# Half of a router's token choice moved into attention, the other half set beside the gather

## The edit

The choice is split by pairs. For pairs 0 to 15 its steps are spread over attention's steps 21 to 33, on VectorE, GpSimd, ScalarE and TensorE; for pairs 16 to 31 they run in the routing block on VectorE while TensorE gathers the first half. The gather uses three sets of PSUM banks instead of two, and the angles a bank of their own that ScalarE copies out. The last pair's normalisation goes from GpSimd to VectorE, the filler matmuls at the end of attention are placed anew and those of routing ahead of the gather are gone. The gates themselves are computed later, beside the gather. Several tiles share memory across the blocks.

```diff
+class Selection:
...
+    def negated(self, eng):
+        return eng.tensor_scalar(self.rows, self.exps, -1.0, -1.0, ALU.mult, ALU.add)
...
+    def top(self, eng, k):
+        return eng.max(self.best[:, k * 8:(k + 1) * 8], self.rows[:, k * T:(k + 1) * T])
...
+class Shared:
+    def __init__(self, nc, ctx):
+        self.patch_cols = ctx.enter_context(nc.sbuf_tensor("patch_cols", [P, 4 * KC * P], F32R))
+        self.raw_cols = ctx.enter_context(nc.sbuf_tensor("raw_cols", [P, 2 * KC * P], F32))
+        self.row_tiles = ctx.enter_context(nc.sbuf_tensor("row_tiles", [P, 3 * D], F32))
+        self.chosen = self.patch_cols[:, :].bitcast(F32)
...
+    def choose(self, eng, consts, part):
+        n = PAIRS * E // 4
+        return eng.tensor_tensor(view(self.patch_cols, 0, TOK, part * n * PS, [[PS, n], [1, PS]]),
+                                 view(self.code_cols, 0, TOK, part * n, [[1, n], [0, PS]]),
+                                 view(consts, 0, TOK, C_SLOT, [[0, n], [1, PS]]), ALU.is_equal)
...
-        patches = [sb(f"patches{j}", KC * P) for j in range(2)]
-        patch_parts = [parts(f"patch{j}", KC * P) for j in range(2)]
-        h_tile = [sb(f"h_tile{j}", D) for j in range(3)]
+        patches = [shared.raw_cols[:, j * KC * P:(j + 1) * KC * P] for j in range(2)]
+        patch_parts = [[shared.patch_cols[:, (2 * j + k) * KC * P:(2 * j + k + 1) * KC * P] for k in range(2)]
+                       for j in range(2)]
+        h_tile = [shared.row_tiles[:, j * D:(j + 1) * D] for j in range(3)]
+        pick = shared.picks[0]
...
+        FIRST_HALF, CHOSEN = 22, PAIRS
+        HALF = PAIRS // 2
+        row_bank = p_av[:, DC * TOK:DC * TOK + TOK]
...
+            def turn_logits():
+                wait(pe, act_lg, HALF)
+                wait(pe, dve_attn, FIRST_HALF - 2)
+                nc.tensor.transpose(row_bank, logits[0:TOK, 0:P], ident_tok).then_inc(pe_rows, 1)
+
+            def turn_codes():
+                wait(pe, act_pT, 2 * PAIRS)
+                wait(pe, pool_code, 1)
+                nc.tensor.transpose(p_t1[0:TOK, 0:P], pick.code, ident).then_inc(pe_codeT, 1)
+
             def second_rows(t):
-                wait(pe, pool_xn2, t + 1)
+                wait(pe, pool_xn2, min(t + 1, PAIRS - 1))
+                wait(pe, dve_xn2, t + 2 - PAIRS)
...
+                if t == PAIRS + 2:
+                    keep_clock_up(nc, consts, p_s, 4)
+                if t == PAIRS + 3:
+                    keep_clock_up(nc, consts, p_s, 1)
                 if exists(t - 3, PAIRS):
                     second_rows(t - 3)
+                if t == PAIRS + 2:
+                    keep_clock_up(nc, consts, p_s, 2)
+                if t == FIRST_HALF - 1:
+                    turn_logits()
                 if exists(t - 1, PAIRS):
                     inverse_sums(t - 1)
                     attend(t - 1)
-                if PAIRS < t < PAIRS + 3:
+                if t == CHOSEN:
+                    turn_codes()
+                if t == PAIRS + 1:
                     keep_clock_up(nc, consts, p_s, 4)
...
+                if t == FIRST_HALF:
+                    wait(act, pe_rows, 1)
...
+                    nc.scalar.activation(pick.exps, row_bank, ACT.Exp, scale=-1.0).then_inc(act_rows, 1)
...
+                if t == CHOSEN:
+                    wait(act, pe_codeT, 1)
+                    nc.scalar.copy(shared.code_cols[0:TOK, 0:P], p_t1[0:TOK, 0:P]).then_inc(act_codes, 1)
...
+                if t == CHOSEN - 5:
+                    wait(dve, pool_neg, 1)
+                    for k in range(IMGS):
+                        pick.top(nc.vector, k).then_inc(dve_top, 1)
+                if t == CHOSEN - 4:
+                    wait(dve, dve_top, IMGS)
+                    pick.above_cut(nc.vector).then_inc(dve_cut, 1)
+                    pick.at_cut(nc.vector).then_inc(dve_cut, 1)
+                if t == CHOSEN - 3:
+                    wait(dve, dve_cut, 2)
+                    pick.count(nc.vector).then_inc(dve_count, 1)
...
+                    for k in range(IMGS):
+                        pick.rank_ties(nc.vector, k).then_inc(dve_rank, 1)
+                if t == CHOSEN - 2:
+                    wait(dve, dve_rank, IMGS)
+                    wait(dve, pool_room, 1)
+                    pick.fitting(nc.vector).then_inc(dve_fit, 1)
+                if t == CHOSEN - 1:
+                    wait(dve, pool_taken, 2)
+                    for k in range(IMGS):
+                        pick.order_taken(nc.vector, k).then_inc(dve_order, 1)
...
+                    if u == PAIRS - 1:
+                        wait(dve, pool_rstd2, PAIRS)
+                        nc.vector.tensor_scalar(xn2_all[0:TOK, u * D:(u + 1) * D], h_all[0:TOK, u * D:(u + 1) * D],
+                                                moments2[0:TOK, 0:1], rstd2[0:TOK, 0:1], ALU.subtract, ALU.mult
+                                                ).then_inc(dve_xn2, 1)
...
+                if t == CHOSEN:
+                    wait(dve, act_codes, 1)
+                    shared.choose(nc.vector, consts, 0).then_inc(dve_chosen, 1)
+                if t == CHOSEN + 1:
+                    shared.choose(nc.vector, consts, 1).then_inc(dve_chosen, 1)
...
+                if t == FIRST_HALF + 1:
+                    nc.gpsimd.memset(pick.zeros, 0.0).then_inc(pool_zero, 1)
+                    wait(pool, act_rows, 1)
+                    pick.negated(nc.gpsimd).then_inc(pool_neg, 1)
+                if t == CHOSEN - 3:
+                    wait(pool, dve_count, 1)
+                    pick.room_left(nc.gpsimd).then_inc(pool_room, 1)
+                if t == CHOSEN - 2:
+                    wait(pool, dve_fit, 1)
+                    pick.fitting_ties(nc.gpsimd).then_inc(pool_taken, 1)
+                    wait(pool, pool_taken, 1)
+                    pick.all_taken(nc.gpsimd).then_inc(pool_taken, 1)
+                if t == CHOSEN - 1:
+                    wait(pool, dve_order, IMGS)
+                    pick.codes(nc.gpsimd).then_inc(pool_code, 1)
...
-            keep_clock_up(nc, consts, banks[0][0], 12)
-            pe.wait_ge(r_gate, 1)
-            for h in range(HALVES):
-                last = nc.tensor.transpose(p_rows[:, h * TOK:(h + 1) * TOK],
-                                           gates[0:TOK, h * HALF * E:(h + 1) * HALF * E], ident[0:TOK, 0:TOK])
-            last.then_inc(r_rowsT, 1)
-            keep_clock_up(nc, consts, banks[0][0], 20)
-            pe.wait_ge(r_code, 1)
-            for h in range(HALVES):
-                last = nc.tensor.transpose(p_cols[0:TOK, h * P:(h + 1) * P],
-                                           code_rows[:, h * TOK:(h + 1) * TOK], ident)
-            last.then_inc(r_codeT, 1)
-            keep_clock_up(nc, consts, banks[0][0], 6)
 
             def gather(q):
 
-                pe.wait_ge(r_chosen, q // (NQ // PARTS) + 1)
-                wait(pe, g_dve, (q - 1) * (DC + 1))
+                wait(pe, r_chosen, max(0, q // (NQ // 4) - 1))
+                wait(pe, a_angle, q)
+                nc.tensor.matmul(p_angle[:, 0:QC], consts[0:TOK, C_ROT:C_ROT + P],
+                                 chosen[0:TOK, q * QC:(q + 1) * QC], start=True, stop=True).then_inc(g_angle, 1)
+                wait(pe, g_dve, (q - 2) * DC)
                 for n in range(QUAD):
                     for c in range(DC):
                         row = (q * QUAD + n) * D + c * P
-                        nc.tensor.matmul(banks[q % 2][c][:, n * E * PS:(n + 1) * E * PS],
-                                         xn2_all[0:TOK, row:row + P],
-                                         chosen[0:TOK, q * QC + n * E * PS:q * QC + (n + 1) * E * PS],
-                                         start=True, stop=True)
-                nc.tensor.matmul(banks[q % 2][DC][:, 0:QC], consts[0:TOK, C_ROT:C_ROT + P],
-                                 chosen[0:TOK, q * QC:(q + 1) * QC], start=True, stop=True).then_inc(g_mm, 1)
-
-            for q in range(NQ):
+                        last = nc.tensor.matmul(banks[q % 3][c][:, n * E * PS:(n + 1) * E * PS],
+                                                xn2_all[0:TOK, row:row + P],
+                                                chosen[0:TOK, q * QC + n * E * PS:q * QC + (n + 1) * E * PS],
+                                                start=True, stop=True)
+                last.then_inc(g_mm, 1)
+
+            nc.tensor.transpose(p_turn[:, 0:TOK], logits[0:TOK, P:2 * P], ident[0:TOK, 0:TOK]).then_inc(r_rowsT, 1)
+            gather(0)
+            gather(1)
+            pe.wait_ge(r_code, 1)
+            nc.tensor.transpose(p_turn[0:TOK, P:2 * P], pick.code, ident).then_inc(r_codeT, 1)
+            for q in range(2, NQ):
                 gather(q)
 
-            keep_clock_up(nc, consts, p_rows, 8)
+            keep_clock_up(nc, consts, p_turn, 8)
...
-            nc.scalar.activation(gates[0:TOK, :], logits[0:TOK, :], ACT.Exp, scale=-1.0).then_inc(r_exp, 1)
```

(191 more changed lines are left out.)

37 lines of the change are left out of this document (5 added, 32 removed).

## What the kernel has to compute

```python
h = patches(x) @ W_tok + b_tok                            # 64 x 49 x 256
h = h + attention(layernorm(h))                           # 16 heads of 16, causal, rotary
X = layernorm(h)
gate = sigmoid(X @ Wr.T)                                  # one value per token and expert
vals, idx = top_k(gate.transpose(0, 2, 1), 6)             # 6 tokens per image and expert
Xg = take(X, idx)                                         # gathered rows
Q, K, V = split(Xg @ Wqkv)                                # per expert, rotary by idx
out = softmax(masked(Q @ K.T)) @ V * vals
h = h + scatter_add(out @ Wo, idx)
```

## The kernel as it stood

| | |
|---|---|
| median of 3 executions | 428.55 us (427.1 to 428.83) |
| the profiled execution | 428.21 us, span of the profile 426.4 us |
| TensorE busy | 391.4 us (92%) |
| VectorE, GpSimd, ScalarE busy | 316.3, 259.5, 205.0 us |
| attention's last copy of `logits` | starts at 299.13 us, takes 0.17 us |
| routing, up to the first gather | 299.3 to 312.57 us |
| the eight gather turns | 312.57 to 332.13 us |
| mean granted TensorE clock, 294 to 301 and 301 to 315 us | 0.81 and 0.85 of full speed |

### One profiled run, no edit

The page is one execution under the profiler, slowest core; times in us unless marked ns, Lnnn a source line. Parts: engine busy times, 40 slices in busy tenths (PEclk is TensorE's granted clock), DMA queues, the critical chain, the costliest instruction groups (busy, mean ns, idle before and its releaser), DMA issues. The chain is left out here.

```text
span 426.4 us, 12193 instructions
## 1 busy us (share of the span) xinstructions
PE 391.4 (92%) x4556; PEld 339.1 (80%) x4556; DVE 316.3 (74%) x731; ACT 205.0 (48%) x525; POOL 259.5 (61%) x233
## 2 busy tenths in 40 slices
PE   7878997899999999999999898997999889999896
PEld 4867886788888998798798677776988788997674
DVE  4656868888888888888888887893586586867264
ACT  4527355355455544544544544552113447665553
POOL 7886586888889888888875746635042364541000
PEclk8989999999999999999999999999699999999999
DMA  8831330121022113011000000000300312200044
GB/s 238 293 116 46 101 97 7 40 62 50 20 72 62 50 51 86 18 50 51 15 14 9 4 2 2 3 3 2 100 0 2 100 37 84 66 14 1 2 151 152
DMA packets 11987, 24.20 MB, mean 57 GB/s; under 512 B 1483, under 2 KB 6283, under 8 KB 11931
## 3 DMA queue, kind: packets, MB, share of 16 engines
q1 hardware_dynamic: 11931, 23.43, 17.9%
HBM read 17.00 MB, written 3.21 MB: 47 GB/s over the span
## 5 line engine op out<-in xcount | busy, mean ns | idle before, releaser
L633 ACT COPY probsT<-p_pT 128x392 f32<-128x392 f32 x64 | 28.0, 488 | 72.1 <-PE p_pT L380 72.1
L839 POOL TENSOR_TENSOR patch_lo<-patches,patch_hi 128x768 fp32r<-128x768 f32 x19 | 36.3, 1913 | 14.9 <-ACT patch_hi L572 14.8
L909 POOL TENSOR_TENSOR small<-small 98x1 f32<-98x1 f32 x32 | 18.0, 563 | 41.3 <-DVE small L811 41.3
L912 POOL TENSOR_SCALAR xn_all<-h_all,small 98x256 f32<-98x256 f32 x32 | 39.3, 1227 | 3.3
L764 DVE TENSOR_REDUCE row_max<-p_s 128x16 f32<-128x784 f32 x32 | 31.1, 972 | 12.8 <-PE p_s L360 12.7
L380 PE MATMUL p_pT<-consts,probs 128*128 128x128 f32 x256 | 34.9, 279 | 3.0 <-issue 3.0
L380 PEld LDWEIGHTS p_pT<-consts,probs 128*128 128x128 f32 x256 | 27.4, 141 | 12.5 <-issue 12.4
L642 ACT ACTIVATE probs<-scores 128x392 f32<-128x392 f32 x64 | 30.9, 532 | 9.4 <-DVE scores L769 9.4
L769 DVE TENSOR_TENSOR scores<-p_s,row_max 128x392 f32<-128x392 f32 x64 | 33.2, 561 | 1.1
L868 POOL TENSOR_SCALAR xn<-h_tile,small 128x256 f32<-128x256 f32 x26 | 32.2, 1237 | 2.7
L389 PE MATMUL p_mix<-w_proj,attnT 128*98 128x256 f32 x128 | 33.0, 380 | 0.5 <-DVE attnT L829 0.5
(11 more groups left out here) (205 smaller groups left out, 1118.1 us busy)
## 6 DMA issues: line engine op xcount, KB each, us to landing
patches<-in_patchesT SPq DMA_DIRECT2D x22, 384.0 KB, 8.8
out_rows<-final SPq DMA_DIRECT2D x8, 392.0 KB
w_e<-in_L_ffn_Wqkv SPq DMA_DIRECT2D x8, 384.0 KB, 3.2
k_blocks<-in_patchesT SPq DMA_DIRECT2D x4, 384.0 KB, 7.4
h_all<-h_tile SPq DMA_DIRECT2D x13, 98.0 KB
wo_e<-in_L_ffn_Wo SPq DMA_DIRECT2D x8, 128.0 KB, 2.5
k_blocks<-in_L_tok_W SPq DMA_DIRECT2D x2, 384.0 KB, 4.6
k_blocks<-in_L_attn_w_qkv SPq DMA_DIRECT2D x1, 768.0 KB, 9.8
```

Of the source, the lines that this page charges most:

```text
L839: nc.gpsimd.tensor_tensor(patch_parts[u % 2][1][:], raw_patches(u), patch_parts[u % 2][0][:].bitcast(F32), ALU.subtract).then_inc(pool_plo, 1)
L912: nc.gpsimd.tensor_scalar(xn2_all[0:TOK, u * D:(u + 1) * D], h_all[0:TOK, u * D:(u + 1) * D], moments2[0:TOK, 0:1], rstd2[0:TOK, 0:1], ALU ...
```

## On the chip

Change in run time: -3.4%.

| | before | after |
|---|---|---|
| median of 4 executions | 428.12 us (427.1 to 428.83) | 413.87 us (413.29 to 414.67) |
| span of the profile | 426.4 us | 412.6 us |
| last copy of `logits`, end | 299.30 us | 298.26 us |
| first gather | 312.57 us | 298.79 us |
| fillers behind the last gather | 332.13 us | 318.33 us |

The ratio of after to before is 0.9661 (95% interval 0.9631 to 0.9691): 3.4% faster, 14.25 us. The column before has one execution more than the table of the kernel before.

The account below looks back on a forecast made before the run. The prediction took one serial chain from attention's last copy through the gather to set the end; -12.5 + 0.5 - 0.8 + 0.8 = -12.0 us gave 416.5 us, range 413.5 to 421.0 us.

Parts of the forecast that it names:

- The wait ahead of the gather: Between attention's last copy and TensorE's first gather: the gather starts about 0.8 us behind attention instead of 13.3, 12.5 us less.
- fillers bore that: Fillers entering routing: weight loads took 216 ns each against 116 ns later; fillers bore the low clock before, now a gather would.
- The second half's choice: Routing block, beside the first two gather turns (4.9 us): selection on half the columns takes 4 us, costing TensorE about 0.5 us.
- The drain: End of attention: last pair's normalisation takes 0.42 us on VectorE instead of 1.22 us on GpSimd, 0.8 us less.
- The insertions into attention: Attention's steps 27 to 31: VectorE gets about 2 us of small operations, waiting only 0.41 us per step; charged 0.8 us.
- The way to a slower kernel: Gather: its gaps hold the clock down for all eight turns, 36.4 us, 16.9 us more, 433.5 us; chance of slower 0.04.
- the middle case: First gather turns: two at the low clock add about 4 us; the new fillers should prevent most of it.

## Afterwards

### Why the prediction was right

The main cause of the gain: the 0/1 matrices of the first half exist when the routing block starts, so TensorE begins to gather 0.53 us behind attention's last copy instead of 13.27 us, and it begins at full clock because fillers kept TensorE busy through attention's drain. The time went from 428.12 to 413.87 us, 14.25 us, against 12.0 us forecast; the profiled spans differ by 13.8 us. The forecast of 416.5 us was 2.6 us too high, and 413.87 us lies only 0.4 us inside the lower end of its range (413.5 to 421.0 us). Point by point:

- **The wait ahead of the gather, forecast 12.5 us less: it was 12.74 us less.** But it was not all waiting for the choice, as the forecast put it. With only the drain's part of the change added to the old kernel (425.0 us), the gap was 10.69 us: 2.6 us of the 13.27 were the price of a low clock, paid by the 24 filler matmul records that ran in 5.19 us at routing's entry and held up the turn of the gates; at full clock they took 2.75 us. The forecast saw the low clock but read those fillers as harmless ("fillers bore that"). Its sum came out all the same because the change removes both, the wait and these fillers; that is luck for this term. So about 3 of the 14 us come with the drain's part and its clock (428.2 to 425.0 us), the other 11 with the rest of the change.
- **Both halves of the split carry weight.** With the second half's choice put ahead of the gather, the gather came 3.97 us later and the kernel took 419.23 us. With the first half's choice put at the head of routing, the gather came 5.62 us later and the kernel took 421.34 us. Two parts of the change were not tried alone: the gates, whose addition and reciprocal (0.29 and 1.75 us on VectorE) stood in the old chain and are made beside the gather now, and the third set of PSUM banks with the angles in a bank of their own.
- **The second half's choice, forecast at 4 us and 0.5 us of TensorE: it took 3.9 us (block entry at 298.64 us to codes at 302.55 us) and cost TensorE nothing.** The eight turns with the turn of the codes among them took 19.54 us, against 19.56 us before.
- **The drain, forecast 0.8 us less: 1.28 us less.** From the last residual addition to the last copy of the logits it took 3.92 us (294.17 to 298.09 us) instead of 5.20 us (293.93 to 299.13 us). The last pair's normalisation was there 0.89 us earlier by this measure; the other 0.39 us lie in the steps behind it, 0.30 us of them in the weight loads of the last routing, 0.42 us at full clock instead of 0.72 us.
- **The insertions into attention, forecast 0.8 us more: 0.56 us more.** 2.1 us of small VectorE operations (the sum of their records) went into the time from step 26 to step 31, which took 27.13 us instead of 26.57 us. With the insertions taken out again it took 26.53 us. Most of the work went into VectorE's idle time, small as its busy share of nine tenths makes that look.
- **The sum.** -12.74 - 0.02 - 1.28 + 0.56 = -13.5 us; the remaining 0.3 us of the spans' difference was there before the edits act (step 26 at 257.85 instead of 258.17 us). Against the forecast the gain of the drain was set 0.5 us too small and that of the wait 0.2 us; the second half's choice was charged 0.5 us too much and the insertions 0.2 us. All four errors lie on one side, which is why the time came out near the end of the range.
- **The way to a slower kernel was real, but not for the reason given.** The forecast named it: gaps in the gather hold the clock down for all eight turns, 36.4 us for them and 433.5 us in all. Without the fillers in the drain the turns took 37.71 us and the kernel 433.64 us, 1.3% slower than before. Gaps were not the reason: TensorE was busy 37.82 of the 38.20 us at the low clock. The fall came ahead of the gather, in the drain (0.91 over its last 4.3 us, 0.50 from the first turn on). That 433.5 us was met so closely is luck: the loss was 19.8 us, not 16.9 us, on a kernel 2.6 us faster than forecast. The chance of 0.04 rested on the fillers holding the clock, and they did: 1.00 from 294 us on. What was wrong is the middle case, "two turns at the low clock add about 4 us". No run showed a middle: the gather kept the clock it was given, full or half, to its end. With 12 filler calls at the entry of routing in place of those in the drain, the clock came up behind them and the kernel took 419.64 us.

The Trainium skill, "TensorE: Matmul & The Clock Gate", section "What's actually happening", has two levels, 1.2 and 2.4 GHz, and says that the throttled one is the default and activity releases it. The levels agree with the granted clocks of 0.50 and 1.00 here, and so does the fall in a drain in which TensorE was busy 2.04 of 4.30 us. The release does not agree for every kind of activity: a gather that kept TensorE busy 37.82 of 38.20 us stayed at 0.50.

### What to carry to other kernels

When a serial choice stands between two TensorE stages, split it by independent groups: make the first group's in the idle slots of the stage before, the next group's beside the consumer's first turns. Whatever then becomes the first work behind the gap inherited TensorE's clock here, 18.2 us over eight turns, so look at the granted clock of the stretch just ahead of it and try fillers there; a stretch that "only fillers" ran through at half speed turns into real time as soon as real work moves into it. Fillers ahead of a turn that the chain needs should be few enough to be done when its operand is.

### What the runs showed of the hardware

The clock had two stable courses for the same instructions. Entered at full clock, the gather ran its 147 weight loads in 20.00 us with the clock at 1.00; entered at half clock, it ran them in 38.20 us at 0.50, and it came up only under filler matmuls: 24 records of them ahead of the gather, as in the kernel before (0.50 from 299.6 to 304.9 us, 0.98 from 305.0 to 309.6 us), or the 16 behind its last turn, which began at 336.58 us:

```profile
336.50:338.50 2.00, 2.00 (x11) 2.00 (x11) 1.02 (x2) 0.86 (x2) 0.00 (x0) 0.50 0.00 0
338.50:339.50 1.00, 0.98 (x9) 0.79 (x7) 0.00 (x0) 0.00 (x0) 0.00 (x0) 0.99 0.00 0
```

The granted clock (third number from the end) goes from 0.50 to 0.99 there, and the experts ran at 1.00. Why the fillers lift it and the gather does not was not tried.

VectorE and GpSimd held each other up. In the changed kernel the addition of 1 to the gates runs beside a GpSimd subtraction:

```profile
307.82 0.95 DVE L229 TENSOR_TENSOR patch_cols<-row_tiles,consts 98x768 fp32r<-98x768 f32 x1
...
308.04 2.40 POOL L1255 TENSOR_TENSOR w_e_lo<-w_e,w_e_hi 128x768 fp32r<-128x768 f32 x1 [11.94 <-ACT w_e_hi L1250]
...
308.69 1.90 DVE L1213 TENSOR_SCALAR row_tiles<-row_tiles 98x256 f32<-98x256 f32 x1
```

In the kernel before the same two operations stand apart:

```profile
300.03 0.29 DVE L1024 TENSOR_SCALAR gates<-gates 98x256 f32<-98x256 f32 x1 [4.81 <-ACT gates L1011]
...
320.62 1.82 POOL L1120 TENSOR_TENSOR w_e_lo<-w_e,w_e_hi 128x768 fp32r<-128x768 f32 x1
```

VectorE's operation takes 1.90 us instead of 0.29 us and ends (310.59 us) just behind GpSimd's (310.44 us); GpSimd's takes 2.40 us instead of 1.82 us. In the four runs that kept the changed routing block the two took 2.40 to 2.41 and 1.90 to 1.91 us as well. TensorE's turns did not wait for it. The Trainium skill, "SBUF — State Buffer", section "Who interferes with whom", calls the port pair that the two share an exclusive lock on which the second to issue blocks until the first is done. VectorE's row agrees. GpSimd's fits it too: when it started, VectorE's comparison of two operands in SBUF (307.82 us) had 0.73 us left to run, and GpSimd took 0.58 us longer. That the comparison is the cause is read from these times; it was not tried alone.
